# A decoder layer on eight cores: expert choice by one match replacement, GpSimd's fills moved, and new orders on four engines

## The chip, the cores and the metric
The kernel runs on the 8 cores of one Trainium2 chip. Each core computes 2 of the 16 sequences, with no traffic between cores. The metric is the device time of the slowest core in microseconds (us), the median of the runs.

## The reference
For a batch of 16 sequences of 128 tokens with 256 features (`x`, and a context `ctx` of the same shape), all in float32:

```python
x = layernorm(x + self_attention(layernorm(x)))      # 16 heads of 16, causal, biases on q, k, v, o
x = layernorm(x + gate * cross_attention(x, ctx))    # rmsnorm ahead, keys masked, gate = sigmoid(xn @ wg.T)
x = layernorm(x + ffn(x))
# ffn: 8 experts of inner width 64, and one shared expert of the same width
logits = x @ gate_w.T
rw, sel = top_k(softmax(logits), 2);  rw = rw / rw.sum()
combine = zeros(T, 8); combine[t, sel] += rw
h = gelu(x @ wd + bd) * combine[:, :, None]
out = h @ wu + combine @ bu + gelu(x @ ws_d.T + bs_d) @ ws_u.T + bs_u
```

Where two logits are equal, the first in order is the one chosen.

## The kernel before
Tokens lie on the 128 partitions. Each engine's program is a list of calls of small functions, written out by hand; the argument b is the sequence (0 or 1), n the attention (0 self, 1 cross), j or half one of two halves. An engine works strictly down its list, and each function waits on semaphores for what it reads. So the order of the calls is the schedule, and the two sequences are interleaved in it.

The steps for one sequence: VectorE takes mean and variance (`statistics_x`), GpSimd makes the deviation (`rstd`, L185), VectorE norms (`norm_x`, L355), TensorE turns (`turn_x`), projects (`key_a`, `query_a`, `value_a`), and makes all scores for the row maxima (`maxima_a`: 16 small mask products, L640, and 16 score products, L657). VectorE takes the negated maxima of 1024 columns of PSUM at a time (`maxima`, L381, two per attention). TensorE turns them (`turn_maxima`), makes the scores anew the other way round (`scores`, L696) and subtracts the maxima (`subtract`, L707); ScalarE exponentiates (`weights`, L276); TensorE applies the weights (`attend`, L721), VectorE transposes the result, takes reciprocals and norms (`attended`, L386, L388; `normalised`, L392, L395); `out_a` projects on top of the residual, which ScalarE has written to PSUM (`residual_a`). Then VectorE and GpSimd make two normed versions (`statistics_a`, `norm_r`, `norm_a`), `turn_xr` turns one, `query_b`, `gate_b`, `key_b`, `value_b` project for the cross attention, which runs the same way (`maxima_b`, products L668 and L677), and `out_b`, `add_b`, `norm_b` give x2. `turn_xr(b)` waits until ScalarE has copied the context's keys and values (`keys_values_b`), since it writes where they were.

The experts: `turn_x2`, `router` (logits and shared inner), `down` (two halves of four experts), gelu on ScalarE (`inner`), the choice of two experts on VectorE (`logits`, `router_choice`, `router_weights`; the weights of the two come from a tanh of half the difference, `router_tanh` on ScalarE), the product of both (`weighted`, L468), `turn_inner`, copies (`inner_turned`), `up` in five pieces, and the last statistics and norm. SyncE issues all weight loads at the start and the two stores at the end.

The four banks of S are shared by both sequences: `maxima_a(1)` cannot start before the exponentials of `weights(0, 0, 1)` have read the banks. `keep_clock` (L598), called by `clock_first`, `clock_out` and `clock_late`, issues products of 512 columns whose results nobody reads. GpSimd makes the masks at the start, then the first deviation, a mask, the second deviation, four fills of the ones beside the values (L204, L205), and then row operations (L211), whose first two `value_a(0)` needs.

Of the kernel before, what the change touches and what calls it, by code (L numbers as in the profile page):

```python
# [14 lines left out]
P = 128  # L15
# [16 lines left out]
OFF = 96  # L32
EXT = P + 2 * OFF
# [5 lines left out]
def decoder_layer(nc, x, ctx_in, mask_in, vecs_in, rows_in, wa_in, wo_a_in, wb_in, wdn_in, wup_in, out):  # L39
    es = ExitStack()  # L40
    with es:
        def sb(name, shape, dt=F32):
            return es.enter_context(nc.sbuf_tensor(name, shape, dt))
# [4 lines left out]
        def each(name, shape, dt=F32):  # L48
            return [sb(f"{name}{b}", shape, dt) for b in range(NB)]

        def sems(names):
# [5 lines left out]
        ones = sb("ones", [P, NE])  # L57
# [44 lines left out]
        lg, top8, is_above, is_second, count, taken, chosen, share = (  # L102
            each(n, [P, NE]) for n in "lg top8 is_above is_second count taken chosen share".split())
        mid, above = (each(n, [P, 1]) for n in ("mid", "above"))
# [75 lines left out]
        def _(pool):  # L180
            gp = nc.gpsimd

            def rstd(b, mv, rs, mv_ok, rs_ok, count=1):
                pool.wait_ge(mv_ok[b], count)
                gp.tensor_tensor(rs[b][:, :], mv[b][:, 1:2], neg_half[:, :], ALU.pow).then_inc(rs_ok[b], 1)  # L185
# [16 lines left out]
            rstd(1, mv_x, rs_x, mvx_ok, rsx_ok)  # L202
            for b in range(NB):
                gp.memset(v_a[b][:, :, 1, :], 1.0)  # L204
                gp.memset(v_b[b][:, :, 1, :], 2.0).then_inc(weight_ok[b], 1)  # L205
            pool.wait_ge(rows_ld, 16)
# [16 lines left out]
        def _(act):  # L223
# [23 lines left out]
            def values_a(b):  # L247
                act.wait_ge(va_mm[b], 1)
                ac.activation(v_a[b][:, :, 0, :], GA[b][:, 0:D].rearrange("p (h d) -> p h d", d=DH),
                              ACT.Copy).then_inc(va_sb[b], 1)  # L250
# [37 lines left out]
            def router_tanh(b):  # L288
                act.wait_ge(mid_ok[b], 1)
                ac.activation(share[b][:, :], lg[b][:, :], ACT.Tanh, bias=mid[b][:, :]).then_inc(tanh_ok[b], 1)  # L290
# [17 lines left out]
            values_a(0)  # L308
            turned_maxima(0, 0)
            keys_a(1)  # L310
            weights(0, 0, 0)
            weights(0, 0, 1)
            residual_a(0)
            keys_values_b(0)
            values_a(1)
            turned_maxima(0, 1)
            residual_a(1)
            weights(0, 1, 0)
            weights(0, 1, 1)
            gate_b(0)  # L320
            turned_maxima(1, 0)
            keys_values_b(1)
            weights(1, 0, 0)
            weights(1, 0, 1)
            gate_b(1)
            turned_maxima(1, 1)
# [3 lines left out]
            turned_x2(0)  # L330
            router_tanh(0)
            shared_inner(0)
            inner(0, 0)
            residual_c(0)
            inner(0, 1)
# [4 lines left out]
            inner(1, 0)  # L340
            inner(1, 1)
            residual_c(1)
# [3 lines left out]
        def _(dve):  # L346
# [88 lines left out]
            def logits(b):  # L435
                dve.wait_ge(lg_mm[b], 1)
                v.tensor_copy(lg[b][:, :], bank(2 * b)[:, BD:BD + NE]).then_inc(lg_sb[b], 1)
                dve.drain()
                v.max(top8[b][:, :], lg[b][:, :])
                dve.drain()  # L440
                v.scalar_tensor_tensor(out=mid[b][:, :], in0=top8[b][:, 0:1], scalar=top8[b][:, 1:2], in1=neg_half[:, :],
                                       op0=ALU.add, op1=ALU.mult).then_inc(mid_ok[b], 1)

            def router_choice(b):
                largest, second = top8[b][:, 0:1], top8[b][:, 1:2]
                v.tensor_scalar(is_second[b][:, :], lg[b][:, :], second, 0.5, ALU.is_equal, ALU.mult)
                v.tensor_scalar(above[b][:, :], largest, second, 0.5, ALU.is_gt, ALU.mult)
                v.tensor_scalar(is_above[b][:, :], lg[b][:, :], second, 0.5, ALU.is_gt, ALU.mult)
                dve.drain()
                v.tensor_tensor_scan(count[b][:, :], ones[:, :], is_second[b][:, :], above[b][:, :], ALU.mult, ALU.add)  # L450
                dve.drain()
                v.scalar_tensor_tensor(out=taken[b][:, :], in0=count[b][:, :], scalar=1.0, in1=is_second[b][:, :],
                                       op0=ALU.is_le, op1=ALU.mult)
                dve.drain()
                v.tensor_tensor(chosen[b][:, :], is_above[b][:, :], taken[b][:, :], ALU.add)
                dve.drain()

            def router_weights(b):
                dve.wait_ge(tanh_ok[b], 1)
                v.scalar_tensor_tensor(out=h[b][:, NE * BD + BD:NE * BD + BD + NE], in0=share[b][:, :], scalar=1.0,  # L460
                                       in1=chosen[b][:, :], op0=ALU.add, op1=ALU.mult).then_inc(comb_ok[b], 1)
# [39 lines left out]
            v.memset(ones[:, :], 1.0)  # L501
            for b in range(NB):
                v.memset(nm[b][:, :, :], 0.0)
                v.memset(h[b][:, NE * BD + BD + NE:], 1.0)
                for st in (st_x, st_b, st_c):
                    v.memset(st[b][:, 6:8], 0.0)
                    v.memset(st[b][:, 8:9], D * EPS_LN)
                v.memset(st_a[b][:, 6:8], 0.0)
                v.memset(st_a[b][:, 8:9], D * EPS_LN * EPS_RMS / (1.0 + EPS_RMS))
                v.memset(st_a[b][:, 9:11], 0.0)  # L510
                last = v.memset(st_a[b][:, 11:12], D * EPS_LN / (1.0 + EPS_RMS))
# [17 lines left out]
            queries_a(1, 1)  # L529
            attended(0, 0)  # L530
            normalised(0, 0)
            maxima(0, 1, 0)
            maxima(0, 1, 1)
# [3 lines left out]
            normed_b(0)  # L537
            queries_b(0, 0)
            queries_b(0, 1)
            attended(0, 1)  # L540
# [29 lines left out]
            weighted(1, 1)  # L570
            inner_turned(1)
            statistics_c(0)
            statistics_c(1)
            norm_c(0)
# [3 lines left out]
        def _(pe):  # L578
# [250 lines left out]
            def clock_first(i):  # L829
                keep_clock(bank(3), 1)  # L830
# [4 lines left out]
            turn_x(0)  # L835
            clock_first(2)
            clock_first(1)
# [9 lines left out]
            query_a(1)  # L847
            value_a(1)
            attend(0, 0)
            maxima_a(1)  # L850
            key_b(0)
            value_b(0)
            out_a(0)
            turn_maxima(0, 1)
            scores(0, 1)
            subtract(0, 1)
            turn_xr(0)
            query_b(0)
            attend(0, 1)
            gate_b(0)  # L860
            maxima_b(0)
            key_b(1)
            out_a(1)
            value_b(1)
# [4 lines left out]
            clock_out(2)  # L869
            query_b(1)  # L870
            clock_out(1)
            maxima_b(1)
            gate_b(1)
            attend(1, 0)
            turn_maxima(1, 1)
            scores(1, 1)
            subtract(1, 1)
            out_b(0)
            attend(1, 1)
            clock_late(1)  # L880
            clock_late(4)
            clock_late(3)
            clock_late(2)
            turn_x2(0)
# [5 lines left out]
            clock_late(5)  # L890
# [7 lines left out]
            down(1, 1)  # L898
            up(0, 2)
            turn_inner(1, 0)  # L900
            up(0, 3)
            turn_inner(1, 1)
            up(1, 4)
# [58 lines left out]
```

## Time and profile before

| | us |
|---|---|
| median of 3 runs | 67.56 (67.21 to 68.07) |
| the profiled execution | 67.63 |
| its span on the profiled core (core 1, the slowest) | 65.2 |
| spans of the 8 cores | 64.3 to 65.2 |
| busy: TensorE 53.0, VectorE 42.3, ScalarE 22.8, GpSimd 13.5 | |

Times in the trace count from the start of the span. What lies around it is 67.63 less 65.2, 2.4 us. A row of the timeline gives the start, the busy time of the piece, the engine, the line in the kernel and the tiles; "x8" is eight instructions merged, and the square bracket is how long the engine had been idle before it and on whom it waited. A matmul's end is modelled, so pieces on TensorE overlap a little.

### The profile page before, as it was taken

The numbers are of one execution on the slowest core, as the hardware profiler recorded it, in microseconds if no ns is written. First come the engines' busy times: TensorE is split into PE (matmuls) and PEld (weight loads), VectorE is DVE, ScalarE is ACT, GpSimd is POOL, SyncE is SP. The second block draws the span as 40 slices with busy tenths as digits, with TensorE's granted clock in tenths as the row PEclk, the third lists the DMA queues.
The fourth block names the chain that finished last, engine by engine and source line by source line (L and its number), as shares of the span: only waits on it lengthen the run. The fifth ranks groups of instructions, "written<-read, shape, count | busy, mean of one in ns | idle before, by whom it ended". The sixth has DMA issues, their size and how long they took to land.

```text
span 65.2 us, 1520 instructions; the slowest of 8 cores (64.3 to 65.2 us)
## 1 busy us (share of the span) xinstructions
PE 53.0 (81%) x595; PEld 36.2 (55%) x595; DVE 42.3 (65%) x131; ACT 22.8 (35%) x47; POOL 13.5 (21%) x30
## 2 busy tenths in 40 slices
PE   3997889979989695999987997669499769989400
PEld 1332755758758473959665575444396448758200
DVE  3733596992559957569955599555887834845450
ACT  0092232075700638310079121596224403550000
POOL 5714389960000051000060000003000030002030
PEclk9999999999999999999999999999999999999995
DMA  0879799999400000000000000000000000000022
GB/s 0 138 174 267 230 348 310 317 317 311 175 0 10 0 0 0 0 0 10 0 0 0 0 0 0 10 0 0 0 0 0 0 0 0 0 0 5 0 77 84
DMA packets 2318, 4.54 MB, mean 70 GB/s; under 512 B 516, under 2 KB 1028, under 8 KB 2312
## 3 DMA queue, kind: packets, MB, share of 16 engines
q1 hardware_dynamic: 2016, 4.40, 22.3%
q10 hardware_dynamic: 296, 0.06, 0.5%
q8 instruction: 4, 0.07, 0.4%
q14 instruction: 2, 0.02, 0.1%
HBM read 4.19 MB, written 0.26 MB: 68 GB/s over the span
## 4 chain that ended last, share of the span: by engine, by line
DVE 41%; PE 28%; issue 8%; DVEq 8%; POOL 5%; DMA 5%; POOLq 1%
DVE nm L381 12%; DMA x_in<-in_x 5%; PE G L759 4%; PE S L696 3%; PE G L721 3%; PE G L590 3%; DVE o_t L395 3%; DVE tn L392 3%; DVE xn L355 3%; PE S L640 2%; DVE ut L386 2%; DVEq L387 2%; POOL rs_b L185 2%; DVEq L489 2%; POOL rs_x L185 2%
## 5 line engine op out<-in xcount | busy, mean ns | idle before, releaser
L381 DVE TENSOR_REDUCE nm<-S 128x8 bf16<-128x1024 f32 x8 | 9.3, 1208 | 1.2 <-PE S L657 0.6
L598 PE MATMUL S<-ones_bf 128*128 128x512 bf16 x17 | 6.5, 528 | 1.1 <-DVE ones_bf L498 1.1
L185 POOL TENSOR_TENSOR rs_r<-mv_r,neg_half 128x1 f32<-128x1 f32 x2 | 1.1, 548 | 17.9 <-DVE mv_a L402 17.9
L185 POOL TENSOR_TENSOR rs_b<-mv_b,neg_half 128x1 f32<-128x1 f32 x2 | 1.2, 586 | 17.4 <-DVE mv_b L352 17.4
L276 ACT ACTIVATE e<-S,key_bias 128x1024 f32<-128x1024 f32 x4 | 4.2, 1110 | 1.4 <-PE S L707 1.4
L276 ACT ACTIVATE e<-S 128x1024 f32<-128x1024 f32 x4 | 3.9, 1021 | 2.0 <-PE S L707 2.0
L211 POOL TENSOR_TENSOR rowt<-rowt 64x512 f32<-64x512 f32 (+3 forms) x4 | 4.4, 1097 | 0.6 <-DVE xn L355 0.3
L816 PE MATMUL G<-wup,h_t 128*128 128x256 f32 x16 | 4.3, 379 | 0.0
L598 PEld LDWEIGHTS S<-ones_bf 128*128 128x128 bf16 x17 | 1.9, 124 | 3.7 <-issue 2.4
L386 DVE STREAM_TRANSPOSE ut<-G 128x512 f32<-128x512 f32 x4 | 2.8, 712 | 1.8 <-PE G L721 1.8
L590 PE MATMUL S<-wdn,t 128*128 128x72 f32 (+1 forms) x16 | 3.3, 330 | 0.0
L816 PEld LDWEIGHTS G<-wup,h_t 128*128 128x128 f32 x16 | 2.9, 190 | 0.3
L759 PE MATMUL G<-t,wb 128*128 128x128 f32 x16 | 2.3, 286 | 0.9 <-DVE t L414 0.9
L272 ACT ACTIVATE nmt<-G 128x128 bf16<-128x128 bf16 x4 | 1.1, 277 | 5.4 <-PE G L684 5.4
L185 POOL TENSOR_TENSOR rs_c<-mv_c,neg_half 128x1 f32<-128x1 f32 x2 | 1.1, 548 | 8.7 <-DVE mv_c L352 8.7
L419 DVE TENSOR_TENSOR q_b<-G,parity 128x256 f32<-128x256 f32 x4 | 1.7, 424 | 1.7 <-PE G L759 1.7
L759 PEld LDWEIGHTS G<-t,wb 128*128 128x128 f32 x16 | 1.9, 191 | 1.5 <-issue 0.8
L721 PE MATMUL G<-e,v_b 128*32 128x128 f32 x64 | 2.2, 276 | 0.5 <-ACT e L276 0.5
L590 PEld LDWEIGHTS S<-wdn,t 128*128 128x128 f32 x16 | 2.4, 190 | 0.3
L590 PE MATMUL G<-wb,o_t 128*128 128x256 f32 x8 | 2.1, 388 | 0.5 <-DVE o_t L395 0.5
L355 DVE TENSOR_SCALAR xn<-x_in,mv_x,rs_x 128x256 f32<-128x256 f32 x2 | 1.6, 824 | 1.4 <-POOL rs_x L185 1.4
L584 PE MATMUL G<-c_t,wb 128*128 128x128 f32 x16 | 2.3, 286 | 0.2 <-DVE ut L386 0.2
(152 smaller groups left out, 118.5 us busy)
## 6 DMA issues: line engine op xcount, KB each, us to landing
wb<-in_wb SPq DMA_DIRECT2D x2, 512.0 KB, 7.9
wa<-in_wa SPq DMA_DIRECT2D x3, 256.0 KB, 4.9
wup<-in_wup SPq DMA_DIRECT2D x1, 640.0 KB, 11.9
wdn<-in_wdn SPq DMA_DIRECT2D x1, 584.0 KB, 10.2
x_in<-in_x SPq DMA_DIRECT2D x2, 128.0 KB, 3.7
c_t<-in_ctx SPq DMA_DIRECT2D x1, 256.0 KB, 6.1
wo_a<-in_wo_a SPq DMA_DIRECT2D x1, 256.0 KB, 7.7
wb<-in_wb SPq DMA_DIRECT2D x1, 256.0 KB, 9.2
```

The source lines that it names most:

```text
L185: gp.tensor_tensor(rs[b][:, :], mv[b][:, 1:2], neg_half[:, :], ALU.pow).then_inc(rs_ok[b], 1)
L211: gp.tensor_tensor(rowt[rows, cols], rowt[rows, cols], high(rowt[rows, :])[:, cols], ALU.subtract).then_inc(part_ok, 1)
L276: ac.activation(e[b][:, 2 * j:2 * j + 2, :, :, :].rearrange("p r c a q -> p (r c a q)"), S[:, 2 * j:2 * j + 2, :, :, :].rearrange("p r c a ...
L355: return v.tensor_scalar(dst[b][:, :], y, mv[b][:, 0:1], rs[b][:, :], ALU.subtract, ALU.mult)
L381: v.tensor_reduce(nm[b][:, 2 * j:2 * j + 2, 0:HP], S[:, 2 * j:2 * j + 2, :, :, :].rearrange("p r c a k -> p r (c a) k"), op=ALU.max, axis= ...
L386: v.transpose(ut[b][:, :, :, :, :].rearrange("p a n s d -> p (a n s d)"), GB[b]).then_inc(u_rd[b], 1)
L584: last = mm(dst[:, c * P:(c + 1) * P], w[:, k, c * P:(c + 1) * P], src[:, k, :], start=(k == 0), stop=(k == KC - 1))
L590: last = mm(dst, src[:, k, :], w[:, k, :], start=start and k == 0, stop=(k == KC - 1), skip_group_check=True)
L598: mm(dst.rearrange("p (n k) -> p n k", k=P), ones_bf[:, :], ones_bf[:, :].unsqueeze(1).to_broadcast([P, 4, P]), start=True, stop=True)
L721: last = mm(GB[b][32 * r:32 * r + 32, i:i + P], v_[b][:, NHC * c + 2 * r + a, :, :].rearrange("p s d -> p (s d)"), e[b][:, r, c, a, :], st ...
L759: last = mm(dst[:, 0:P], wb[:, 0, k, c * P:(c + 1) * P], t2[b][:, k, :], start=(k == 0), stop=(k == KC - 1))
L816: last = mm(GA[b][:, 0:D], h_t[b][:, (i + 2) % EC, :], wup[:, i, :], start=False, stop=(i == EC - 1), skip_group_check=True)
```

## The change
Router: the six instructions that find the two experts (three comparisons, a scan that counts equal values, two more) become a match replacement, which puts MARK in place of the first element equal to each of eight given values, and one comparison with MARK. Of the eight values two are the largest logits and six are a fill of -3e38, for which six more columns of the same fill stand behind the logits. GpSimd: the four fills go ahead of the second deviation. The rest are moves of whole calls in the lists. `maxima(0, 1, *)` goes ahead of `attended(0, 0)` on VectorE, and `maxima_a(1)` ahead of `attend(0, 0)` on TensorE. The diff, its core:

```diff
@@ GpSimd @@
-            rstd(1, mv_x, rs_x, mvx_ok, rsx_ok)
             for b in range(NB):
                 gp.memset(v_a[b][:, :, 1, :], 1.0)
                 gp.memset(v_b[b][:, :, 1, :], 2.0).then_inc(weight_ok[b], 1)
+            rstd(1, mv_x, rs_x, mvx_ok, rsx_ok)
@@ ScalarE @@
             values_a(0)
+            keys_a(1)
             turned_maxima(0, 0)
-            keys_a(1)
+            residual_a(0)
             weights(0, 0, 0)
             weights(0, 0, 1)
-            residual_a(0)
-            keys_values_b(0)
             values_a(1)
             turned_maxima(0, 1)
-            residual_a(1)
             weights(0, 1, 0)
             weights(0, 1, 1)
+            residual_a(1)
+            keys_values_b(0)
+            keys_values_b(1)
             gate_b(0)
             turned_maxima(1, 0)
-            keys_values_b(1)
             weights(1, 0, 0)
             weights(1, 0, 1)
+            turned_maxima(1, 1)
             gate_b(1)
-            turned_maxima(1, 1)
...
             turned_x2(0)
+            shared_inner(0)
             router_tanh(0)
-            shared_inner(0)
             inner(0, 0)
+            inner(0, 1)
             residual_c(0)
-            inner(0, 1)
...
             inner(1, 0)
+            residual_c(1)
             inner(1, 1)
-            residual_c(1)
@@ VectorE @@
             def router_choice(b):
-                largest, second = top8[b][:, 0:1], top8[b][:, 1:2]
-                v.tensor_scalar(is_second[b][:, :], lg[b][:, :], second, 0.5, ALU.is_equal, ALU.mult)
-                v.tensor_scalar(above[b][:, :], largest, second, 0.5, ALU.is_gt, ALU.mult)
-                v.tensor_scalar(is_above[b][:, :], lg[b][:, :], second, 0.5, ALU.is_gt, ALU.mult)
-                dve.drain()
-                v.tensor_tensor_scan(count[b][:, :], ones[:, :], is_second[b][:, :], above[b][:, :], ALU.mult, ALU.add)
-                dve.drain()
-                v.scalar_tensor_tensor(out=taken[b][:, :], in0=count[b][:, :], scalar=1.0, in1=is_second[b][:, :],
-                                       op0=ALU.is_le, op1=ALU.mult)
-                dve.drain()
-                v.tensor_tensor(chosen[b][:, :], is_above[b][:, :], taken[b][:, :], ALU.add)
-                dve.drain()
+                two_and_fill = top8[b][:, :].rearrange("p (n k) -> p n k", k=NE)[:, :, 0:2]
+                v.match_replace(left[b][:, :], two_and_fill, lg[b][:, :], MARK)
+                dve.drain()
+                v.tensor_scalar(chosen[b][:, :], left[b][:, 0:NE], MARK, 0.5, ALU.is_equal, ALU.mult)
 
             def router_weights(b):
                 dve.wait_ge(tanh_ok[b], 1)
+                dve.drain()
...
-            v.memset(ones[:, :], 1.0)
+                v.memset(lg[b][:, :], FILL)
+                v.memset(top8[b][:, :], FILL)
...
+            maxima(0, 1, 0)
+            maxima(0, 1, 1)
             attended(0, 0)
             normalised(0, 0)
-            maxima(0, 1, 0)
-            maxima(0, 1, 1)
...
             normed_b(0)
+            attended(0, 1)
             queries_b(0, 0)
             queries_b(0, 1)
-            attended(0, 1)
...
+            statistics_c(0)
             inner_turned(1)
-            statistics_c(0)
+            norm_c(0)
             statistics_c(1)
-            norm_c(0)
@@ TensorE @@
             query_a(1)
+            maxima_a(1)
+            attend(0, 0)
             value_a(1)
-            attend(0, 0)
-            maxima_a(1)
-            key_b(0)
-            value_b(0)
-            out_a(0)
             turn_maxima(0, 1)
             scores(0, 1)
             subtract(0, 1)
+            out_a(0)
+            key_b(0)
+            value_b(0)
+            attend(0, 1)
             turn_xr(0)
             query_b(0)
-            attend(0, 1)
+            key_b(1)
+            maxima_b(0)
+            value_b(1)
+            out_a(1)
             gate_b(0)
-            maxima_b(0)
-            key_b(1)
-            out_a(1)
-            value_b(1)
             turn_maxima(1, 0)
             scores(1, 0)
             subtract(1, 0)
             turn_xr(1)
-            clock_out(2)
             query_b(1)
-            clock_out(1)
             maxima_b(1)
+            attend(1, 0)
             gate_b(1)
-            attend(1, 0)
             turn_maxima(1, 1)
             scores(1, 1)
+            clock_out(1)
             subtract(1, 1)
+            clock_out(2)
             out_b(0)
+            clock_late(5)
+            clock_late(4)
             attend(1, 1)
+            clock_late(3)
+            turn_x2(0)
+            clock_late(2)
             clock_late(1)
-            clock_late(4)
-            clock_late(3)
-            clock_late(2)
-            turn_x2(0)
             router(0)
             down(0, 0)
             out_b(1)
             down(0, 1)
             turn_inner(0, 0)
-            clock_late(5)
             up(0, 4)
             up(0, 0)
             turn_x2(1)
...
             down(1, 1)
+            turn_inner(1, 0)
             up(0, 2)
-            turn_inner(1, 0)
             up(0, 3)
+            up(1, 4)
             turn_inner(1, 1)
-            up(1, 4)
```

## Rows read from the trace of the kernel before
**Rows 1.** The page: the span, and the shares of the chain that ended last.
```profile
span 65.2 us, 1520 instructions; the slowest of 8 cores (64.3 to 65.2 us)
...
DVE 41%; PE 28%; issue 8%; DVEq 8%; POOL 5%; DMA 5%; POOLq 1%
```
**Rows 2.** The timeline of core 1, 5 to 10 us (start, busy us, engine, line).
```profile
5.22 0.45 POOL L200 TENSOR_SCALAR_AFFINE_SELECT earlier_query<-earlier_query 128x320 bf16<-128x320 bf16 x1
...
8.10 0.31 POOL L204 MEMSET v_a<- 128x256 f32 x1
8.18 1.12 DVE L355 TENSOR_SCALAR xn<-x_in,mv_x,rs_x 128x256 f32<-128x256 f32 x1 [0.68 <-POOL rs_x L185]
...
8.43 0.61 PE L619 MATMUL S<-t,wa 128*128 128x128 f32 x4
...
9.62 0.47 DVE L374 SCALAR_TENSOR_TENSOR q_a<-S,vecs,parity 128x256 f32<-128x256 f32 x1
```
**Rows 3.** Groups of VectorE by form: busy us, mean ns, idle before.
```profile
L355 DVE TENSOR_SCALAR x<-y_b,mv_b,rs_b 128x256 f32<-128x256 f32 x2 | 0.8, 412 | 1.1 <-POOL rs_b L185 1.1
```
**Rows 4.** The timeline, 15 to 20 us, TensorE and ScalarE.
```profile
15.25 1.16 PE L619 MATMUL G<-t,wa 128*128 128x128 f32 x8
15.34 1.94 ACT L276 ACTIVATE e<-S 128x1024 f32<-128x1024 f32 x2 [0.86 <-PE S L707]
...
17.33 1.08 PE L721 MATMUL G<-e,v_a 128*32 128x128 f32 x32
...
18.34 0.43 PE L640 MATMUL S<-later_key,identb 32*32 32x512 bf16 x16
...
18.71 0.41 PE L657 MATMUL S<-k_a,q_a 32*128 32x128 bf16 x16
...
19.34 1.13 PE L584 MATMUL G<-c_t,wb 128*128 128x128 f32 x8 [0.22 <-DVE ut L386]
```
**Rows 5.** The timeline, 24 to 31 us, TensorE and VectorE.
```profile
24.83 0.41 PE L748 MATMUL G<-identf,xr 128*128 128x128 f32 x2
...
26.57 0.87 DVE L419 TENSOR_TENSOR q_b<-G,parity 128x256 f32<-128x256 f32 x2 [0.87 <-PE G L759]
28.06 0.72 DVE L386 STREAM_TRANSPOSE ut<-G 128x512 f32<-128x512 f32 x1 [0.62 <-PE G L721]
...
30.06 2.32 DVE L381 TENSOR_REDUCE nm<-S 128x8 bf16<-128x1024 f32 x2
```
**Rows 6.** The timeline of the first router, 48 to 53 us.
```profile
48.01 0.17 DVE L439 MAX8 top<-lg 128x8 f32<-128x8 f32 x1
...
48.40 0.22 DVE L446 TENSOR_SCALAR is_second<-lg,top 128x8 f32<-128x8 f32 x1
...
48.83 0.37 ACT L298 ACTIVATE h<-G 128x256 f32<-128x256 f32 x1
...
49.76 0.17 DVE L460 SCALAR_TENSOR_TENSOR h<-share,chosen 128x8 f32<-128x8 f32 x1
...
52.79 0.41 DVE L355 TENSOR_SCALAR x<-y_b,mv_b,rs_b 128x256 f32<-128x256 f32 x1 [0.44 <-POOL rs_b L185]
```
**Rows 7.** The timeline, 55 to 62 us.
```profile
55.78 1.02 PE L590 MATMUL S<-wdn,t 128*128 128x256 f32 x4
...
56.84 0.38 ACT L298 ACTIVATE h<-S 128x256 f32<-128x256 f32 x1 [0.59 <-PE S L590]
...
57.14 0.76 DVE L468 TENSOR_TENSOR hc<-h 128x256 f32<-128x256 f32 x2
...
58.10 0.49 ACT L302 ACTIVATE h_t<-G 128x384 f32<-128x384 f32 x1 [0.59 <-PE G L803]
...
59.24 1.89 PE L816 MATMUL G<-wup,h_t 128*128 128x256 f32 x8
```
**Rows 8.** The page: the granted TensorE clock in 40 slices, in tenths of full.
```profile
PEclk9999999999999999999999999999999999999995
```
**Rows 9.** The timeline of the first clock products.
```profile
1.06 4.45 PE L598 MATMUL S<-ones_bf 128*128 128x512 bf16 x10 [1.06 <-DVE ones_bf L498]
```

More of the change, by code:

```diff
@@ L32 @@
 OFF = 96
+FILL = -3.0e38
+MARK = 3.0e38
 EXT = P + 2 * OFF
@@ L56, in decoder_layer @@
         ones_bf = sb("ones_bf", [P, P], BF16)
-        ones = sb("ones", [P, NE])
         neg_half = sb("neg_half", [P, 1])
@@ L101, in decoder_layer @@
         warm = sb("warm", [P, 1])
-        lg, top8, is_above, is_second, count, taken, chosen, share = (
-            each(n, [P, NE]) for n in "lg top8 is_above is_second count taken chosen share".split())
-        mid, above = (each(n, [P, 1]) for n in ("mid", "above"))
+        lg, left = (each(n, [P, NE + 6]) for n in ("lg", "left"))
+        top8 = each("top8", [P, 4 * NE])
+        chosen, share = (each(n, [P, NE]) for n in ("chosen", "share"))
+        mid = each("mid", [P, 1])
         h = each("h", [P, NE * BD + BD + NE + 1])
@@ L289, in router_tanh @@
                 act.wait_ge(mid_ok[b], 1)
-                ac.activation(share[b][:, :], lg[b][:, :], ACT.Tanh, bias=mid[b][:, :]).then_inc(tanh_ok[b], 1)
+                ac.activation(share[b][:, :], lg[b][:, 0:NE], ACT.Tanh, bias=mid[b][:, :]).then_inc(tanh_ok[b], 1)
             def shared_inner(b):
@@ L436, in logits @@
                 dve.wait_ge(lg_mm[b], 1)
-                v.tensor_copy(lg[b][:, :], bank(2 * b)[:, BD:BD + NE]).then_inc(lg_sb[b], 1)
+                v.tensor_copy(lg[b][:, 0:NE], bank(2 * b)[:, BD:BD + NE]).then_inc(lg_sb[b], 1)
                 dve.drain()
-                v.max(top8[b][:, :], lg[b][:, :])
+                v.max(top8[b][:, 0:NE], lg[b][:, 0:NE])
                 dve.drain()
@@ L835, in _ @@
             turn_x(0)
+            clock_first(1)
             clock_first(2)
-            clock_first(1)
             key_a(0)
```

## The prediction
> **What bounds the kernel now.** I read four views. The page first: 65.2 us of span, and in the chain that ended last VectorE has 41% and TensorE 28% [rows 1]. The reader is to see that no engine bounds it alone: two sequences per core hand one another from VectorE to TensorE to ScalarE, so only an instruction on the chain counts, and a busy total says little. Then the timeline around each edited place: where an instruction starts at once after the one ahead on its engine, its engine's order sets it; where it idled, its releaser does. From that I replay the new orders by hand. A group's duration is the row's; a group on TensorE starts a little before the end of the one ahead (17.33 + 1.08 is 18.41, and the next starts at 18.34 [rows 4]; 0.16 behind the heavier ones is my estimate). Last, the profile's clock line, for the rival that ends slower.
>
> **Step 1, GpSimd: the ones go ahead of the second deviation.** In the kernel before, the four fills of v_a and v_b start at 8.10 just as VectorE starts xn of sequence 1 at 8.18, and that takes 1.12 [rows 2]. The same form, 256 SBUF columns with two column scalars, takes 0.41 in x2 when GpSimd is idle [rows 3]. After the change the fills start when the affine select ends, 5.22 + 0.45 = 5.67 [rows 2], and four at some 0.25 apart end by 6.8. The second deviation starts at 7.59 either way: nothing is queued late behind the fills. They now lie beside t1 and the statistics of VectorE. I price that at 0, bounds 0 and 0.2. xn then ends at 8.6 and not 9.30, but not all of the 0.7 arrives. TensorE's query product for chunk 1 starts at 8.43 and lasts 0.61 [rows 2], so it ends at 9.04, and the second q_a can start at about 9.10, not 9.62. **Gain 0.52**, carried by maxima(0,0), the scores and the exponentials. Their two exponentials, which end at 15.34 + 1.94 = 17.28 before, end at 16.76 [rows 4]. The Trainium skill (SBUF — State Buffer, "Who interferes with whom") says that a VectorE instruction in a two-port mode and a GpSimd instruction lock one another out entirely. By it xn would be back at 0.41, as the row of x2 has it, and t1, which reads PSUM, would not be held; the sum is the same by the rule and by the rows.
>
> **Step 2, middle: maxima(0,1) ahead of attended(0,0), with maxima_a(1) ahead of attend(0,0) on TensorE.** It frees sequence 1 and delays sequence 0.
> TensorE ends query_a(1) at 15.25 + 1.16 - 0.52 = 15.9 and must then wait for the exponentials, 16.76: **0.9 idle**, where value_a(1) used to run. The masks and products of maxima_a(1) take 0.78 (18.34 to 18.71 + 0.41 = 19.12 [rows 4]), so they end at 17.6 and VectorE's two maxima run from 17.63 for 2.35 (2.32 behind other work [rows 5]) to 19.98. attended and normalised(0,0) come behind them, 2.00 by the starts at 28.06 and 30.06 [rows 5], and end at 21.98. TensorE has meanwhile done attend(0,0), value_a(1), the turn, scores and subtract of sequence 1, until 21.86. Then out_a(0), key_b(0), value_b(0) and attend(0,1): durations 1.02, 1.13, 1.02 and 1.08 (key_b and attend by [rows 4], the other two by the form at 55.78 [rows 7]), 3.6 by their starts, from 22.12 to 25.75. turn_xr(0) waits behind them, and for v_b of ScalarE, ready at about the same time. So it starts at 25.76, against 24.83 [rows 5]: **0.93 late**.
> It comes back at once. Before, VectorE idled 0.87 ahead of the queries and 0.62 ahead of the transposed attention between 24.83 and 30.06 [rows 5]. After, attend(0,1) is long done when t2 is, so its transpose fills the first gap, and the queries are ready when it ends. 5.23 - 0.87 - 0.62 = 3.74, and maxima(1,0) start at 29.50, not 30.06: **0.56 ahead**. The step is thus worth nothing beside the 0.52 already won, +0.04. I keep 0.56 to the end of sequence 0's second attention. Bounds: 0.5 worse if v_b or key_b is late (turn_xr slips one for one), 0.15 better if independent VectorE instructions overlap as neighbours do.
> In the second attention TensorE has slack: out_a(1) and gate_b(0) end near 32.0, ahead of or with the maxima. clock_out(1) goes between scores(1,1) and subtract(1,1), one product of 512 columns, 0.21 at 2.4 GHz (half of the 0.43 [rows 9]), which makes the last exponentials only 0.35 earlier; with clock_late(5) and (4) ahead of attend(1,1), 0.43 more. That lies beside the second deviation and the norm of sequence 0, ahead of which the transposed attention cannot run in VectorE's order. Cost 0. If that cover were gone it would be 0.64.
>
> **Step 3, router.** From is_second to the weighted share it takes 49.76 - 48.40 = 1.36: three independent instructions, then a scan, two more and their drains [rows 6]. The new chain has a match replacement over 14 columns and one comparison. A short dependent step is 0.25 to 0.27 (MAX8 0.17 plus drain and issue), an independent one 0.13. match_replace isn't in the trace: lower bound that of MAX8, one step of 0.26; upper bound 1.0, twice the whole 0.42 of a 256-column form plus drains; I take 0.39, nearest to MAX8 since it too handles eight values and few columns, with one more short pass. With 0.34 for the comparison and its drain the chain is 0.73. **Gain 0.63 for each sequence.** The skill (VectorE: DVE Perf Modes, "Two Vector instructions with no wait between them") says that a match replacement is two instructions; by it the extra 0.13 is right, and with one the gain would be 0.76. The gelu of the first half, behind the tanh on ScalarE, ended at 49.20 [rows 6], 48.6 after, as the share is ready; the new ScalarE order is at no cost, since residual_c moves to a place where inner(0,1) is done, though it leaves h_t(0) almost no slack.
> x2(1) at 52.79 [rows 6] is on VectorE's own chain: weighted, add_b(1), statistics. It gets both, 0.56 + 0.63 = **1.19 earlier**, and turn_x2(1), which waited for it, too (TensorE's up(0,0) ends at 51.9 to 52.0, just ahead).
>
> **Step 4, the end.** Router 1 gains a second 0.63, but only its first half. hc(1,0) starts at 57.14 - 1.19 - 0.63 = 55.32 and ends at 55.74. The second half waits for the gelu of down(1,1): 55.78 + 1.02 - 1.19 = 55.61 on TensorE, then 0.38 on ScalarE: 56.0, when hc(1,1) may start [rows 7]. The inner turn of half 0 ends at 56.2, its copy of 0.49 at 56.75 [rows 7], up(1,4) starts at 56.9 and takes 0.51, the second turn 0.22: the last products start at 57.6, against 59.24. They last 1.89 as before. **Gain 1.65** at the end of TensorE; behind it statistics, deviation, norm and store are unchanged, 65.2 - 61.13 = 4.07. statistics_c(0) and norm_c(0) run beside those products. The removed memset and the four new ones lie in VectorE's wait for x: 0.
>
> **Sum.** 0.52 + 0.04 + 0.63 + 0.46 = 1.65 of 65.2, so 63.55 of span. The profiled execution was 67.63 with 2.4 around the span; the runs' median is 67.56, so **65.9 us**, 2.4% less.
>
> **The rivals.** A measurement of this kernel tells about 2% from no change: 66.2 and 68.9 are the bounds.
> A. The clock falls: slower. The first ten clock products take 4.45, 0.43 each for 512 columns, 1.2 GHz, twice what they take at 2.4 [rows 9]. The page has the clock full until the last slices, 63.6 us on, when TensorE has been idle since 61.13 [rows 7, 8]; the new gap of 0.9 at 15.9 is longer than the idle pieces of 0.6 that I see in the middle, and clock products that sat behind down(0,1) are gone, leaving 0.75 idle there. If it falls, the path's TensorE work behind the gap doubles: it decides from 3.0 us of such work on, 1.65 of gain eaten and 1.35 lost. 69 us, 4%. Against it: the clock was still full two microseconds behind the last product. The Trainium skill (TensorE: Matmul & The Clock Gate, "Part 1: The HAM clock gate") says that the throttled state is the default and activity releases it; the first ten products agree.
> B. The middle costs: turn_xr(0) later than 25.76 and the filled gaps don't line up. At the 0.5 of step 2, and with less at the end, 66.5. For it: four groups and a v_b wait all end at one moment. 22%.
> C. The match replacement is dear, 1.0: both routers gain nothing, 67.0. Only its price decides; 8%.
> D. It comes out better: the replacement at one step, neighbours overlapping, the end bound by hc alone: 0.15 + 0.13 + 0.13 + 0.2 more, 65.3. 16%.
> E. The front gains nothing, because something other than xn is next, the row operations on GpSimd or a transfer of weights: 66.4. 8%. Against it: the transfers' users didn't wait in the trace.
> My own forecast, 65.9 +- 0.3: 42%. Faster by over 2% are D, most of mine and a little of B and E: 0.58. Same: 0.36. Slower: 0.06. The range, with D and B in it and C nearly: 65.1 to 67.0.
>
> **What would show it.** xn(1) at 0.41, and maxima(0,0) starting at 10.5 and not 11.0. A TensorE gap of 0.9 ahead of maxima_a(1); turn_xr(0) about 0.9 later than 24.83, maxima(1,0) 0.5 ahead of 30.06. From the match replacement to the share 0.7. turn_x2(1) near 52.1, last products near 57.6. The forecast is wrong if turn_xr(0) starts after 26.3, if clock or product times double behind 16, or if the last products wait for something other than h_t(1).

## The result, and the profile after

The changed kernel takes 67.81 us (median of 20 runs, 67.23 to 68.58), the kernel before on the same footing 67.35 (20 runs). Ratio 1.0066, 95% interval 1.0043 to 1.0089: slower by 0.7%, where 65.9 us, 2.4% less, was forecast, with a range of 65.1 to 67.0. The medians are of all runs, while the ratios leave out runs in which a die lost clock or that took over 1.5% longer than the same kernel's fastest; in the experiments e1, e4 and e8 some of these have ordinary spans, and by the medians e1 is 0.4% and e4 0.2% faster than the kernel before, and e8 1.7% slower.

| | before | after |
|---|---|---|
| median, us | 67.35 | 67.81 |
| the profiled execution | 67.63 | 67.44 |
| its longest span | 65.2 | 65.7 |
| its shortest span | 64.3 | 63.8 |
| busy TensorE, VectorE | 53.0, 42.3 | 53.3, 41.6 |

The first thing to see is that the spans have come apart. The view of the cores, changed kernel:

```profile
core 0: 63.8 us, clock 0.998
core 1: 65.7 us, clock 0.974
core 2: 65.4 us, clock 0.992
```

Six of the eight cores, 63.8 to 64.2, are faster than the fastest core of the kernel before, 64.3; two are slower than its slowest. Over 19 runs, 97 of the 152 spans lie between 63.4 and 64.6, 55 between 65.2 and 66.0, and none between. The metric is the slowest core, and only one run had no core in the upper group; it was the fastest, 67.23.

The page of core 1, against [rows 1] and [rows 8]:

```profile
PEclk9999955999999999999999999999999999999999
...
PE 56%; DVE 13%; ACT 8%; issue 6%; DVEq 5%; DMA 4%; POOL 2%; POOLq 1%; ACTq 0%
```

In that core the chain has gone over from VectorE to TensorE, and in two slices, 8.2 to 11.5 us, the granted clock is at half. For comparison, the first norm, the first turn and the first projections on core 1 of the kernel before:

```profile
5.29 0.53 DVE L355 TENSOR_SCALAR xn<-x_in,mv_x,rs_x 128x256 f32<-128x256 f32 x1 [0.74 <-POOL rs_x L185]
```
```profile
5.96 0.41 PE L604 MATMUL G<-identf,xn 128*128 128x128 f32 x2 [0.46 <-DVE xn L355]
...
6.99 1.16 PE L584 MATMUL G<-t,wa 128*128 128x128 f32 x8 [0.18 <-ACT t L238]
```

The changed kernel, the timeline of the front of core 1 (one block for each engine):

```profile
4.96 1.54 DVE L357 TENSOR_SCALAR xn<-x_in,mv_x,rs_x 128x256 f32<-128x256 f32 x1 [0.74 <-POOL rs_x L187]
...
8.86 0.41 DVE L357 TENSOR_SCALAR xn<-x_in,mv_x,rs_x 128x256 f32<-128x256 f32 x1 [0.68 <-POOL rs_x L187]
...
12.58 2.36 DVE L383 TENSOR_REDUCE nm<-S 128x8 bf16<-128x1024 f32 x2 [0.57 <-PE S L653]
```
```profile
4.89 0.45 POOL L202 TENSOR_SCALAR_AFFINE_SELECT earlier_query<-earlier_query 128x320 bf16<-128x320 bf16 x1
5.29 0.31 POOL L205 MEMSET v_a<- 128x256 f32 x1
...
6.04 0.31 POOL L206 MEMSET v_b<- 128x256 f32 x1
8.27 0.56 POOL L187 TENSOR_TENSOR rs_x<-mv_x,neg_half 128x1 f32<-128x1 f32 x1 [1.92 <-DVE mv_x L354]
```
```profile
1.06 4.08 PE L594 MATMUL S<-ones_bf 128*128 128x512 bf16 x10 [1.06 <-DVE ones_bf L493]
6.64 0.41 PE L600 MATMUL G<-identf,xn 128*128 128x128 f32 x2 [1.51 <-DVE xn L357]
...
7.66 1.77 PE L580 MATMUL G<-t,wa 128*128 128x128 f32 x8 [0.18 <-ACT t L240]
```

On core 2, the other one in the upper group, the half speed is there from the turn on:

```profile
6.66 0.66 PE L600 MATMUL G<-identf,xn 128*128 128x128 f32 x2 [1.15 <-DVE xn L357]
...
7.96 1.95 PE L580 MATMUL G<-t,wa 128*128 128x128 f32 x8
```

The same on core 0, one of the six faster ones:

```profile
6.23 0.41 PE L600 MATMUL G<-identf,xn 128*128 128x128 f32 x2 [0.72 <-DVE xn L357]
...
7.25 1.16 PE L580 MATMUL G<-t,wa 128*128 128x128 f32 x8 [0.18 <-ACT t L240]
...
10.75 2.36 DVE L383 TENSOR_REDUCE nm<-S 128x8 bf16<-128x1024 f32 x2 [0.60 <-PE S L653]
```

xn(1) is at 0.41, as forecast. But the first norm, xn(0), took 0.52 or 0.53 before and takes 1.54, on all eight cores. On core 1 it starts at 4.96 and ends at 6.50, 0.15 behind the last fill. The affine select is at work when it starts, the fills follow without a gap, and it does not end before they do. The profile shows all of that wait as busy time. TensorE's ten clock products end at 5.14, and the turn of xn waits, 1.51 idle. On core 1 the eight projection products then take 1.77 instead of 1.16, and what follows is at half speed to about 11.5.

Where the time went, by differences of starts in core 1 of the kernel before and cores 0 and 1 of this:

| stretch | before | core 0 | core 1 |
|---|---|---|---|
| first norm to first maxima | 5.72 | 6.21 | 7.62 |
| first maxima to maxima(1,0) | 19.05 | 19.14 | 19.16 |
| maxima(1,0) to x2(0) | 15.41 | 15.44 | 15.43 |
| x2(0) to x2(1) | 7.32 | 6.51 | 6.52 |
| x2(1) to the last norm | 9.74 | 9.29 | 9.27 |
| sum | 57.24 | 56.59 | 58.00 |

The stretch with the router is 0.8 shorter and the end 0.46, the middle is 0.1 longer. The front is 0.49 longer in this comparison. It takes 6.20 or 6.21 on five cores, against 5.71 or 5.72 on three of the kernel before, whose other cores have 5.42 to 6.17. On the two cores whose first projections run at half speed it takes 7.62 and 7.28, which is 1.9 and 1.6 longer. Core 1's span has grown by less than its sum, as its first norm starts 0.33 earlier than in the kernel before. The router of sequence 0 on core 1 takes 0.56 from the first instruction of the match replacement to the weighted share, where [rows 6] have 1.36:

```profile
50.10 0.08 DVE L448 MATCH_VALUE_LOAD left<-top,lg 128x8 f32 x1
50.17 0.16 DVE L448 MATCH_REPLACE8 left<-top,lg 128x14 f32<-128x14 f32 x1
50.41 0.17 DVE L450 TENSOR_SCALAR chosen<-left 128x8 f32<-128x8 f32 x1
50.66 0.17 DVE L455 SCALAR_TENSOR_TENSOR h<-share,chosen 128x8 f32<-128x8 f32 x1
```

### The profile page after: what moved, and what is told of

Read it like the earlier page. It is cut to its first block, busy times and chain, and to the rows that moved or that the text cites. A ratio compares the mean times of both kernels' runs of the same rounds, so it can differ in the third digit from the quotient of the medians.

```text
span 65.7 us, 1513 instructions; the slowest of 8 cores (63.8 to 65.7 us)
## 1 busy us (share of the span) xinstructions
PE 53.3 (81%) x595; PEld 37.8 (58%) x595; DVE 41.6 (63%) x128; ACT 22.7 (35%) x47; POOL 13.5 (21%) x30
## 4 chain that ended last, share of the span: by engine, by line
PE 56%; DVE 13%; ACT 8%; issue 6%; DVEq 5%; DMA 4%; POOL 2%; POOLq 1%; ACTq 0%
PE G L586 11%; PE S L692 7%; ACT e L278 6%; DVE nm L383 6%; PE G L580 5%; DMA x_in<-in_x 4%; PE S L586 4%; DVEq L389 3%; PE G L717 3%; PE S L636 3%; PE G L755 3%; PE G L812 3%; DVE xn L357 2%; PE S L594 2%; DVEq L484 2%
## 5 line engine op out<-in xcount | busy, mean ns | idle before, releaser
L376 DVE SCALAR_TENSOR_TENSOR q_a<-G,vecs,parity 128x256 f32<-128x256 f32 x3 | 1.4, 481 | 2.8 <-PE G L615 2.8
L580 PE MATMUL G<-t,wa 128*128 128x128 f32 x16 | 2.9, 340 | 0.2 <-ACT t L240 0.2
L580 PEld LDWEIGHTS G<-t,wa 128*128 128x128 f32 x16 | 2.4, 232 | 0.8 <-ACT t L240 0.7
L251 ACT ACTIVATE v_a<-G 128x256 f32<-128x256 f32 x2 | 0.8, 384 | 5.7 <-PE G L586 5.7
L268 ACT ACTIVATE k_b<-G 128x256 f32<-128x256 f32 x2 | 0.8, 383 | 5.7 <-PE G L586 5.7
```

Of the source, the lines that this page charges most:

```text
L580: last = mm(dst[:, c * P:(c + 1) * P], w[:, k, c * P:(c + 1) * P], src[:, k, :], start=(k == 0), stop=(k == KC - 1))
```

## The experiments

Theory S: the fills stall xn(0), the late turn leaves TensorE idle, and this costs half speed on some cores. Rival M: the new orders of the middle cost. Rival C: the clock falls because of something else, above all the new gap of 0.9 behind query_a(1). The ratios of the experiments are to the kernel before on the same chip. "Half speed" is the lower of the two clocks, at which the eight first projection products take about 2 us and not 1.16.

**The fills back (e1).** Only GpSimd's order is undone.

```diff
+            rstd(1, mv_x, rs_x, mvx_ok, rsx_ok)
             for b in range(NB):
                 gp.memset(v_a[b][:, :, 1, :], 1.0)
                 gp.memset(v_b[b][:, :, 1, :], 2.0).then_inc(weight_ok[b], 1)
-            rstd(1, mv_x, rs_x, mvx_ok, rsx_ok)
```

> The changed kernel with one part undone: the four fills on GpSimd stand behind the second deviation again. Theory S (stall and clock): in the changed kernel the fills run against the first norm xn(0), which takes 1.54 us instead of 0.53 on all 8 cores; TensorE idles 0.5 to 1.5 before the first turn, and on some cores (1 and 2 in its profile) the first projections then run at half speed, which costs these 1.5 more. With the fills back xn(0) is 0.53 again, xn(1) 1.12, no core has projections at half speed, and the router's 0.80 and the end's 0.47 are left less 0.09 of the middle: 1.2 below the kernel before, ratio 0.982, all spans within 63.2 to 64.2. Rival M (the orders of the middle cost): fills are a side matter, spans stay near 65.5 and the ratio near 1.00. Rival C (clock falls because of something else, such as the gap behind query_a(1)): some cores stay at 65.4 to 66 and the rest near 63.8.

Measured 67.00 (before 67.29), ratio 0.990 (0.986 to 0.994). xn(0) is 0.52 or 0.53 on all cores, and no span in the runs of the ratio is over 64.7: the upper group is gone. The spans are near those that S expects, which were 63.2 to 64.2. One core has a little of the half speed left, 1.23 for its eight products. The ratio is 0.8% less good than it said; what lies around the span is in the section on the prediction.

**The fills alone (e2),** in the kernel before.

```diff
-            rstd(1, mv_x, rs_x, mvx_ok, rsx_ok)
             for b in range(NB):
                 gp.memset(v_a[b][:, :, 1, :], 1.0)
                 gp.memset(v_b[b][:, :, 1, :], 2.0).then_inc(weight_ok[b], 1)
+            rstd(1, mv_x, rs_x, mvx_ok, rsx_ok)
```

> The kernel before with only the four fills moved ahead of the second deviation. Theory S: xn(0) 1.54, xn(1) 0.41, front 0.49 later on every core and about 1.9 later on some; slowest core 66.5 to 67.3 of span, ratio 1.02 to 1.03. My forecast's own step 1: 0.52 less, ratio 0.992. Rival M: no slower than the kernel before.

69.08, ratio 1.025 (1.022 to 1.028). This part alone is 2.5% slower. xn(0) takes 1.54 and xn(1) 0.41 on all its cores. TensorE at the front of core 6:

```profile
6.52 0.41 PE L604 MATMUL G<-identf,xn 128*128 128x128 f32 x2 [1.62 <-DVE xn L355]
...
7.54 2.08 PE L584 MATMUL G<-t,wa 128*128 128x128 f32 x8 [0.18 <-ACT t L238]
```

Cores 1, 2 and 6 of its profile have spans of 66.3 to 66.9, the five whose projections took 1.16 have 64.9 to 65.6.

**The fills late (e3),** behind the row operations, in the changed kernel.

```diff
-            for b in range(NB):
-                gp.memset(v_a[b][:, :, 1, :], 1.0)
-                gp.memset(v_b[b][:, :, 1, :], 2.0).then_inc(weight_ok[b], 1)
             rstd(1, mv_x, rs_x, mvx_ok, rsx_ok)
             pool.wait_ge(rows_ld, 16)
-            pool.wait_ge(weight_ok[1], 1)
...
                     pool.wait_ge(part_ok, 2 * i + k + 1)
+            for b in range(NB):
+                gp.memset(v_a[b][:, :, 1, :], 1.0)
+                gp.memset(v_b[b][:, :, 1, :], 2.0).then_inc(weight_ok[b], 1)
```

> The changed kernel with the four fills behind GpSimd's row operations, where neither norm runs. Theory S: xn(0) 0.41 to 0.53 and xn(1) 0.41, the forecast's 0.52 at the front comes after all, and with the rest the ratio is 0.975, spans 62.8 to 63.6. If the fills then make the first attention wait (GpSimd would end them near 15, attend(0,0) is at 17.5), less. Rival M: near 1.00.

66.18, ratio 0.984 (0.979 to 0.989). The expectation was 0.975. Both norms are short, 0.52 or 0.53 and 0.41, on all cores. On two cores the stretch from the first norm to the first maxima is 5.19, which is the gain of 0.52 that step 1 of the forecast had; on the others it is 5.40 to 5.88. The slowest core of the profile, core 5:

```profile
7.51 0.41 DVE L356 TENSOR_SCALAR xn<-x_in,mv_x,rs_x 128x256 f32<-128x256 f32 x1 [0.68 <-POOL rs_x L187]
7.91 0.71 PE L614 MATMUL G<-t,wa 128*128 128x128 f32 x4 [0.43 <-DMA wa<-in_wa]
```

Here TensorE waits 0.43 for the query weights, the next thing that is late (rival E of the forecast). The same wait is up to 1.13 in e7 and 1.26 in e9, each time on a core with the longest span of the profile; in the profiles of the kernel before and of the changed one no core has it.

**More clock products (e4).** The stall stays, but TensorE has 14 products at the start instead of 10.

```diff
-            keep_clock(bank(3), 10)
+            keep_clock(bank(3), 14)
```

> The changed kernel with 14 clock products at the start instead of 10, the stall left as it is. They cover most of TensorE's idle time ahead of the first turn. Theory S: xn(0) still 1.54, but no core runs its first projections at half speed; all cores 63.6 to 64.4 of span, ratio 0.990 to 0.995. If the stall alone costs and the half speed is only a sign of it, the slow cores stay at 65.4 to 66 and the ratio at 1.007. If the clock rises late because of the four more cold products, up to 0.6 worse.

67.15, ratio 0.994 (0.989 to 0.998), 1.3% below the changed kernel's; by the medians it is 1.0%. xn(0) is still 1.54 on every core, eight products take 1.16 on every core, and all spans are at most 64.8. On core 1:

```profile
1.06 5.57 PE L594 MATMUL S<-ones_bf 128*128 128x512 bf16 x14 [1.06 <-DVE ones_bf L493]
6.46 0.38 PE L600 MATMUL G<-identf,xn 128*128 128x128 f32 x2
...
7.46 1.16 PE L580 MATMUL G<-t,wa 128*128 128x128 f32 x8 [0.18 <-ACT t L240]
```

So the stall does not bring the half speed by itself. That the idle time is filled is only part of the edit: cores 2 and 5 still idle for 1.06 and 0.64 and run at full speed too. On all eight cores the clock had risen during the products: the turn behind them takes 0.38 or 0.41, which is full speed. e4 does not tell the filled idle time from the longer work ahead of it.

**More clock products in the kernel before (e10),** the control: 14 instead of 10.

> The kernel before with 14 clock products at the start instead of 10: the control for e4. If e4's gain over the changed kernel came from keeping the clock behind the stall, the kernel before, which has no such idle time, gains nothing: 0.998 to 1.004, with up to 0.5 more on cores whose x comes early, as the products are then in the way. If more clock products were good in any case, 0.99.

67.95, ratio 1.008 (1.005 to 1.011). That is outside the 0.998 to 1.004 expected: where there is little idle time they are in the way (the first projections start at 7.67 on one core and 7.58 on another, against 6.99 at the latest before). So a measure that costs the kernel before 0.8% gains 1.3% where the stall is, both by the ratios.

**Fewer clock products (e8).** The kernel before with 7 instead of 10: a longer idle time without a stall of VectorE.

```diff
-            keep_clock(bank(3), 10)
+            keep_clock(bank(3), 7)
```

> The kernel before with 7 clock products at the start instead of 10, nothing else. No stall of VectorE, but TensorE idles 0.6 to 1.3 longer ahead of the first turn. If the idle time alone brings half speed, as theory S says, cores in two groups appear: near 65 and near 66.5, ratio 1.01 to 1.02, with xn(0) at 0.53. If the stall of VectorE is what costs, ratio 1.00.

68.38, ratio 1.014 (1.007 to 1.021). xn(0) is 0.52 to 0.53 throughout, yet five of eight cores have projections of 2.04. Core 5:

```profile
1.06 3.17 PE L598 MATMUL S<-ones_bf 128*128 128x512 bf16 x7 [1.06 <-DVE ones_bf L498]
5.75 0.66 PE L604 MATMUL G<-identf,xn 128*128 128x128 f32 x2 [1.52 <-DVE xn L355]
6.20 1.06 PE L598 MATMUL S<-ones_bf 128*128 128x512 bf16 x2
7.05 2.04 PE L584 MATMUL G<-t,wa 128*128 128x128 f32 x8
```

The two clock products last 1.06; the same two last 0.59 on core 0 of the changed kernel. That is the lower of the two clocks, 1.2 GHz, as in [rows 9]. A stall of VectorE isn't needed, then: fewer products ahead, with more idle time behind them, are enough. e8 changes both together and doesn't tell them apart. The length of the idle time alone doesn't decide. In the profiles of the kernel before, the changed one, e2 and e8 together, 10 cores ran their first projections at half speed; their idle times were 0.72 to 1.62. Of the other cores 14 had such a one too, and 8 a shorter one or none. Eight of the ten are like core 5 here and core 2 of the changed kernel: all clock products at half speed, the turn too (0.66), so nothing shows that the clock had risen at all. On two, core 1 of the changed kernel and core 6 of e2, it had risen during the products (ten in 4.08 and 3.84), the turn took 0.41, and it fell behind it. Only on these two do the records of the granted clock show it, with 0.52 and 0.50 from 8 to 9 us; on core 2 of the changed kernel and core 5 here they stay at 1.00. Which cores are struck stays open.

**The router alone (e5),** in the kernel before: the tiles, columns of fill and functions of the choice as changed, GpSimd's fills and all lists as before. The core of the edit:

```diff
+                v.match_replace(left[b][:, :], two_and_fill, lg[b][:, :], MARK)
+                dve.drain()
+                v.tensor_scalar(chosen[b][:, :], left[b][:, 0:NE], MARK, 0.5, ALU.is_equal, ALU.mult)
```

> The kernel before with only the match replacement in the router (its drain, columns of fill and memsets with it); all orders of before. Accounting of the changed kernel's trace: from mid to the weighted share 0.56 instead of 1.36, so x2(1) 0.80 earlier; behind it only what the gelu of the second half lets through, some 0.3 to 0.5. Ratio 0.982 to 0.988, last norm near 61.3. If the router were hidden behind something, 0.995 or more.

66.61 (before 67.26), ratio 0.989 (0.985 to 0.993). In the trace x2(0) to x2(1) takes 6.60, 0.72 less than before where 0.80 was expected, and x2(1) to the last norm 9.25, 0.49 less. The last norm starts at 61.27 at the latest, 1.26 before the 62.53 of the kernel before, as expected. The measured ratio is less good than that, and than the 0.982 to 0.988 expected.

**The orders alone (e6),** with the router and the fills as before; of the diff, everything in the lists of ScalarE, VectorE and TensorE:

```diff
             query_a(1)
+            maxima_a(1)
+            attend(0, 0)
             value_a(1)
...
```

> The kernel before with only the new orders on ScalarE, VectorE and TensorE; router and fills as before. My accounting says that the middle gives 0.1 back, late clock products cost nothing and the end gains up to 0.2: ratio 0.998 to 1.002, all cores 64.3 to 65.4. Rival M, that the new gap of 0.9 behind query_a(1) lowers the clock on some cores: spans of 66 and more, ratio above 1.01.

67.78, ratio 1.008 (1.003 to 1.012): 0.5 us dearer, where 0.998 to 1.002 was expected. By stretches the middle is 0.1 longer and the end 0.23 (x2(1) to last norm 9.97). So rival M has a share: the new orders cost, though no core's first projections run at half speed. Rival C can be looked at here directly, since the gap is in it. On core 2:

```profile
18.17 0.57 PE L640 MATMUL S<-later_key,identb 32*32 32x512 bf16 x16 [0.92 <-ACT e L276]
18.67 0.41 PE L657 MATMUL S<-k_a,q_a 32*128 32x128 bf16 x16
```

TensorE idles 0.92 there on every core of the changed kernel and of e1, e3 and e6. The mask products behind it are 0.14 longer than in [rows 4], but the score products take 0.41 as there: the clock did not fall behind this gap, which rules out C in its main form.

**The old middle (e7, e11).** The changed kernel with the fills late, and the lists of before from query_a(1) to gate_b(1); clock_out(1) and (2) back in their places.

```diff
             query_a(1)
-            maxima_a(1)
-            attend(0, 0)
             value_a(1)
+            attend(0, 0)
+            maxima_a(1)
...
-            clock_out(1)
             subtract(1, 1)
-            clock_out(2)
```

> The changed kernel with the fills behind the row operations (as in e3) and with the lists of before from query_a(1) to gate_b(1) on all engines, clock_out(1) no longer between scores and subtract. By the traces the old middle is 0.1 shorter: ratio 0.981 to 0.984, a tenth of a microsecond below e3. If the context's weights arrive late for the earlier key_b(0), no better than e3, 0.984 to 0.988.

66.00, ratio 0.980 (0.974 to 0.986), and once more, with five rounds:

> e7_old_middle once more, for its interval, beside e9 on the same chip: ratio 0.978 to 0.983, spans 62.8 to 64.0.

65.80 against 67.43, ratio **0.975 (0.972 to 0.979)**: faster than both kernels, and a little below the 0.978 to 0.983 expected. In its profile the spans are 62.7 to 63.6. Its slowest core's norms, with the first maxima:

```profile
5.00 0.52 DVE L356 TENSOR_SCALAR xn<-x_in,mv_x,rs_x 128x256 f32<-128x256 f32 x1 [0.74 <-POOL rs_x L187]
7.89 0.41 DVE L356 TENSOR_SCALAR xn<-x_in,mv_x,rs_x 128x256 f32<-128x256 f32 x1 [0.68 <-POOL rs_x L187]
10.52 2.36 DVE L382 TENSOR_REDUCE nm<-S 128x8 bf16<-128x1024 f32 x2 [0.60 <-PE S L652]
```

**All orders old (e9),** with the new router and the fills late. Against the kernel above, the list of VectorE near its end; ScalarE's and TensorE's ends change likewise:

```diff
-            statistics_c(0)
             inner_turned(1)
-            norm_c(0)
+            statistics_c(0)
             statistics_c(1)
+            norm_c(0)
...
```

> The kernel before with the match replacement and the fills behind the row operations, every list as before. By the traces of e3, e5 and e6 the new orders at the end gain nothing with the new router (x2(1) to the last norm 9.25 with the old end, 9.28 with the new) and cost 0.23 with the old router. So this should equal e7_old_middle within 0.3%: ratio 0.978 to 0.984. If the new end is worth its 0.2, it is 0.3% above e7's.

66.21, ratio 0.983 (0.979 to 0.987). I expected e7's value within 0.3%; it is 0.3% above e7's and 0.8% above e11's, and within its own range. The longest spans of the two are alike (medians 63.85 and 63.7); the difference lies mostly around the span, 2.3 against 2.0. On the slowest cores the new end issues the first store at 58.9 and the old one at 61.1. That this is why is not shown, and the kernel before speaks against it: it has the old end and 1.9 around the span.

## Why the prediction was wrong

**Step 1, the fills: the step that failed.** I priced the moved fills "beside t1 and the statistics" at 0 to 0.2 and never put them beside norm_x(0). The row that the price starts from gives it away: the affine select runs from 5.22 to 5.67 [rows 2], so fills that follow it run to 6.7, while xn(0) starts at 5.29 in that trace. I had even read that xn(1) was held by fills, 1.12 for 0.41, and moved them onto the other instruction of the same form. xn(0)'s 0.53 for 0.41 looks like a wait too: it ended 0.15 after the affine select, as it now ends 0.15 after the last fill. I had cited a rule for it: the Trainium skill (SBUF — State Buffer, "Who interferes with whom") says that VectorE in a two-port mode and GpSimd contend for a shared pair of ports, and that whoever issues first has it for the whole instruction. The 1.54 agrees with it, and here the wait went on over all four fills. I applied the rule to t1 and forgot xn(0). So instead of 0.52 less the front took 0.49 more: 6.20 to the first maxima, where the two best cores of e3 have 5.19, a miss of 1.0 before any half speed. e1, e2 and e3 show it from both sides.

**Rival A, the clock.** It did happen, but at another place. I looked at the gap in the middle and at the place behind down(0,1) and gave it 4%; neither fell, as the granted clock in the page is full from 11.5 us on. It is the time around the first turn, where TensorE now idles for 1.51 on core 1 against 0.46 before on the same core, with the clock either not seen to be up yet or falling again. That makes the front 1.1 to 1.6 longer where it strikes (e2 and the changed kernel), and with a third of the cores in the upper group nearly every run has one. e4 takes it away with the stall in place, e8 brings it without a stall; whether the idle time or the amount of work ahead of it decides, neither tells. The Trainium skill (TensorE: Matmul & The Clock Gate, "Part 1: The HAM clock gate") says that the throttled state is the default and that activity releases it. The traces agree as far as they go: the first clock products run at half speed on every core, and with 14 of them the projections take 1.16 on every core, while with 7 they take 2.04 on five.

**Step 2, the middle,** was right as a mechanism and nearly in size, though its sign came out wrong. TensorE's gap came out at 0.92 (0.9 forecast). From the end of the exponentials on core 0 to turn_xr(0) it is 26.23 - 17.02 = 9.21, forecast 9.00. The stretch from the first maxima to maxima(1,0) is 0.1 longer, where I had a gain of 0.04. Against the old middle (e7) it is 0.15 longer in e3, and the next stretch 0.04. The ratios of e7 and e11 (0.980 and 0.975) against that of e3 (0.984) would allow a loss of up to 0.9%, which is rival B's size, but the intervals overlap and the stretches show 0.19, some 0.3%.

**Step 3, the router,** right in kind, too small: 0.56 for the chain where I had 0.73, so 0.80 less in the chain and not 0.63. From x2(0) to x2(1) the router alone (e5) gives 0.72 of it, and the changed kernel has 0.81. The match replacement is two instructions, as the Trainium skill has it (VectorE: DVE Perf Modes, "Two Vector instructions with no wait between them"), and the trace shows both, but the load takes a step of 0.07 and not 0.13.

**Step 4, the end.** Forecast 0.46, measured 0.46 in the changed kernel. But e5 has 0.49 with the old lists, so it is the router's. Behind x2(0) the new lists are worth 0.05 (15.80 against 15.85 in e5).

**The sum.** It had 1.65 less of span. A core without half speed has 0.65 less by the stretches, a miss of 1.0, all of it in the front, since the router's extra gain and the middle's loss nearly cancel; half speed puts 1.1 to 1.4 more on the cores that it strikes here. With the fills harmless (e3) the time is 66.2 against the forecast 65.9. Also wrong was the fixed 2.4 around the span. In the median it is 1.9 for the kernel before, 2.0 for the changed one and e11, 2.3 in e9 and 2.55 in e5. Changes of the longest span therefore don't come through one to one: the median of e5's is 1.2 shorter and its time 0.65. What fills this time isn't in the traces. It stays open.

## What to carry to other kernels

When work moves on GpSimd, look through the whole new interval for VectorE instructions of a form that GpSimd has been seen to hold up, also ahead of the one that the move is meant to free; an instruction that is 0.12 longer than its twin is a warning. Look at the spans of all cores, not the slowest one's profile: two groups with nothing between them can mean that a chance event costs, and one that strikes a core in three strikes nearly every run of eight. The number of products that keep a clock up is chosen for the idle time of one version, so any stall ahead of the first real work has to be checked against it.

## What the runs showed that I had not expected

An idle time of 0.92 in the middle of dense work left TensorE at full speed on every core, while with one of 0.72 to 1.62 right behind the first products some cores lost up to 1.6 us and others nothing. On most of the struck cores the granted clock in the records stays at 1.00 while products run at half speed, so the duration of the products is the better witness. A median time around the span that differs by 0.6 us between kernels so alike was new too. And 14 clock products instead of 10 cost the kernel before 0.8%: on all eight cores TensorE is still at them when the first norm is ready.
